# The gating pipeline of a routed FFN, one step deeper

## The diff under test

The logits of a group are turned with `pick` one gate step later, and on TensorE ahead of the next group's logits instead of behind the second half of the hidden layer. Routing, tanh, ranks, places and scatters follow one step later, and so do both tables. Each engine's list has one more gate step at the end.

```diff
             def gate_step(s):                      # GpSimd
-                g = s - 3
+                g = s - 4
...
             def gate_step(s):                      # TensorE, after hidden(s % 2, (0, 1), g_w1)
+                if inside(s - 2, GROUPS):
+                    pe.wait_ge(g_lgT, s - 1)
+                    hold(pe, g_sh, s - 2)
+                    for j in range(GR):
+                        last = nc.tensor.matmul(pX[:, j * E:(j + 1) * E], lgT[:, j * P:(j + 1) * P], pick[:], start=True, stop=True)
+                    last.then_inc(g_pick, 1)
                 if inside(s - 1, GROUPS):          # logits
...
                 if inside(s, GROUPS):
                     hold(pe, g_h, s * KC)
                     hidden(s % 2, (2, 3), g_w1)
-                if inside(s - 1, GROUPS):
-                    pe.wait_ge(g_lgT, s)
-                    hold(pe, g_sh, s - 1)
-                    for j in range(GR):
-                        last = nc.tensor.matmul(pX[:, j * E:(j + 1) * E], lgT[:, j * P:(j + 1) * P], pick[:], start=True, stop=True)
-                    last.then_inc(g_pick, 1)
-                if inside(s - 2, GROUPS):
-                    b = (s - 2) % 2
+                if inside(s - 3, GROUPS):
+                    b = (s - 3) % 2
...
-                    pe.wait_ge(g_oh, s - 1)
-                    hold(pe, g_pos, s - 2)
+                    pe.wait_ge(g_oh, s - 2)
+                    hold(pe, g_pos, s - 3)
...
-            for s in range(3, EARLY + 4):          # TensorE's list
+            for s in range(3, EARLY + 5):
                 gate_step(s)
             table(1)
-            for s in range(EARLY + 4, GROUPS):
+            for s in range(EARLY + 5, GROUPS):
                 gate_step(s)
             step(-1)
             gate_step(GROUPS)
             step(0)
+            gate_step(GROUPS + 1)
             step(1)
-            gate_step(GROUPS + 1)
+            gate_step(GROUPS + 2)
             step(2)
+            step(3)
             table(2)
-            for s in range(3, SGROUPS - 1):
+            for s in range(4, SGROUPS - 1):
                 step(s)
...
-                route, place = inside(s - 2, GROUPS), inside(s - 3, GROUPS)      # VectorE
+                route, place = inside(s - 3, GROUPS), inside(s - 4, GROUPS)
...
             gate_step(GROUPS + 2)                  # VectorE's list
+            gate_step(GROUPS + 3)
             rest()
             step(2)
+            step(3)
             tabled(EARLY_SLOTS, LATE_SLOTS, 2)
```

More of the change, by code:

```diff
@@ L388, in gate_step @@
             def gate_step(s):
-                g = s - 3
-                if s == 3:
+                g = s - 4
+                if s == 4:
                     row_scales(QUADS - 1)
@@ L417, in _ @@
                 step_gnn(s)
-            for s in range(3, GROUPS + 3):
+            for s in range(4, GROUPS + 4):
                 gate_step(s)
@@ L541, in gate_step @@
                     hidden(s % 2, (0, 1), g_w1)
+                if inside(s - 2, GROUPS):
+                    if s == 2:
+                        pe.wait_ge(c_dv, 2)
+                    pe.wait_ge(g_lgT, s - 1)
[3 more added lines that the diff above has]
+                    last.then_inc(g_pick, 1)
                 if inside(s - 1, GROUPS):
@@ L554, in gate_step @@
                     hidden(s % 2, (2, 3), g_w1)
-                if inside(s - 1, GROUPS):
-                    if s == 1:
-                        pe.wait_ge(c_dv, 2)
-                    pe.wait_ge(g_lgT, s)
-                    hold(pe, g_sh, s - 1)
-                    for j in range(GR):
-                        last = nc.tensor.matmul(pX[:, j * E:(j + 1) * E], lgT[:, j * P:(j + 1) * P], pick[:], start=True, stop=True)
-                    last.then_inc(g_pick, 1)
-                if inside(s - 2, GROUPS):
-                    b = (s - 2) % 2
-                    if s == 2:
+                if inside(s - 3, GROUPS):
+                    b = (s - 3) % 2
+                    if s == 3:
                         pe.wait_ge(c_msk, 3)
                         pe.wait_ge(x1_ok, GROUPS)
-                    pe.wait_ge(g_oh, s - 1)
-                    hold(pe, g_pos, s - 2)
+                    pe.wait_ge(g_oh, s - 2)
+                    hold(pe, g_pos, s - 3)
                     nc.tensor.matmul(pF[:, 0:(GR + 1) * E], before[:], oh[:, b, :, :].rearrange("p g e -> p (g e)"),
@@ L767, in gate_step @@
                     nc.scalar.activation(lgT[:], pAG[:], ACT.Identity, bias=bg_col[:, 0:1]).then_inc(g_lgT, 1)
[L768 to L771, removed]
+                if inside(s - 3, GROUPS):
+                    b = (s - 3) % 2
+                    act.wait_ge(g_sh, s - 2)
+                    hold(act, g_prob, s - 4)
                     nc.scalar.activation(th[:, b, :, :], sh[:, b, :, :], ACT.Tanh, scale=0.5).then_inc(g_th, 1)
@@ L792, in _ @@
             gate_step(GROUPS + 1)
-            for s in range(1, SGROUPS):
+            step(1)
+            gate_step(GROUPS + 2)
+            for s in range(2, SGROUPS):
                 step(s)
@@ L974, in gate_step @@
                 stat = s == 2
-                b, d = (s - 2) % 2, (s - 3) % 2
-                n, m, k = (s - 2) * ROUTE, (s - 3) * PLACE, (s - 2) * SOFT
+                b, d = (s - 3) % 2, (s - 4) % 2
+                n, m, k = (s - 3) * ROUTE, (s - 4) * PLACE, (s - 3) * SOFT
                 lg = pX[:, 0:GR * E].rearrange("p (g e) -> p g e", g=GR)
@@ L984, in gate_step @@
                 if route:
-                    dve.wait_ge(g_pick, s - 1)
+                    dve.wait_ge(g_pick, s - 2)
                     red(mx[:, b, :], lg, AX.X, ALU.max).then_inc(g_dve, 1)
                 if place:
-                    dve.wait_ge(g_rk, s - 2)
+                    dve.wait_ge(g_rk, s - 3)
                     tt(rk[:, d, :, :], pF[:, 0:GR * E].rearrange("p (g e) -> p g e", g=GR),
@@ L1006, in gate_step @@
                 if route:
-                    dve.wait_ge(g_sh, s - 1)
+                    dve.wait_ge(g_sh, s - 2)
                     stt(mt[:, b, :, :], sh[:, b, :, :], 0.0, rev[:], ALU.is_ge, ALU.mult).then_inc(g_dve, 1)
@@ L1018, in gate_step @@
                     dve.wait_ge(g_place, m + 3)
-                    nc.vector.tensor_copy(pos[:, s - 3, :], posf[:, d, :]).then_inc(g_pos, 1)
+                    nc.vector.tensor_copy(pos[:, s - 4, :], posf[:, d, :]).then_inc(g_pos, 1)
                 if stat:
@@ L1035, in gate_step @@
                 if route:
-                    dve.wait_ge(g_th, s - 1)
+                    dve.wait_ge(g_th, s - 2)
                     ts(den[:, b, :, :], th[:, b, :, :], -1.0, 1.0, ALU.mult, ALU.add).then_inc(g_pdve, 1)
@@ L1053, in gate_step @@
                     dve.wait_ge(g_pdve, k + 4)
-                    nc.vector.reciprocal(xrow[:, (s - 2) * GR:(s - 1) * GR, PROB], ssum[:, b, :]).then_inc(g_prob, 1)
+                    nc.vector.reciprocal(xrow[:, (s - 3) * GR:(s - 2) * GR, PROB], ssum[:, b, :]).then_inc(g_prob, 1)
                 if place:
-                    dve.wait_ge(g_base, s - 2)
+                    dve.wait_ge(g_base, s - 3)
             def tabled(first, count, nth):
@@ L1194, in _ @@
                 gate_step(s)
-            for s in range(3, EARLY + 3):
+            for s in range(3, EARLY + 4):
                 gate_step(s)
             full_blocks()
-            gate_step(EARLY + 3)
+            gate_step(EARLY + 4)
             tabled(0, EARLY_SLOTS, 1)
-            for s in range(EARLY + 4, GROUPS - 1):
+            for s in range(EARLY + 5, GROUPS - 1):
                 gate_step(s)
@@ L1209, in _ @@
             gate_step(GROUPS + 2)
+            gate_step(GROUPS + 3)
             rest()
             step(2)
+            step(3)
             tabled(EARLY_SLOTS, LATE_SLOTS, 2)
-            for s in range(3, SGROUPS + 1):
+            for s in range(4, SGROUPS + 1):
                 step(s)
```

## The program it belongs to

```python
x = x + gnn(layernorm(x), adj, ...)
xf = layernorm(x).reshape(-1, 128)
H = gelu(xf @ W1 + b1)                        # 128 -> 512
probs = softmax(H @ Wg + bg)                  # 8 experts
assign = argmax(probs)
for e in range(8):
    y = H @ Wd[e] + bd[e]
    out = out + where(assign == e, probs[:, e] * y, 0)
x = x + out
```

## Where the time went without the edit

| | before |
|---|---|
| median of 3 runs | 536.35 us (535.89 to 536.94) |
| profiled execution | 535.93 us, span 534.2 us |
| TensorE (PE) busy | 498.3 us, 93% of the span |
| VectorE (DVE) busy | 382.7 us, 72% |
| ScalarE (ACT) busy | 330.4 us, 62% |
| GpSimd (POOL) busy | 374.6 us, 70% |
| chain that ended last | PE 83%, DVE 8%, ACT 2% |

### One profiled run, no edit

How to read it: one execution, slowest core, us unless ns; L and a number is a source line. 1 busy time by engine, 2 the same in 40 slices (tenths; PEclk the granted TensorE clock), 3 DMA queues, 4 the chain that set the end, 5 groups by cost and what they waited for, 6 DMA issues and landing times.

```text
span 534.2 us, 10170 instructions
## 1 busy us (share of the span) xinstructions
PE 498.3 (93%) x2978; PEld 411.8 (77%) x2978; DVE 382.7 (72%) x1167; ACT 330.4 (62%) x564; POOL 374.6 (70%) x363
## 2 busy tenths in 40 slices
PE   5889999999999999999999999999888999999991
PEld 3668888888888888888777766767577899999880
DVE  3688768788887888878998986767545655555541
ACT  3566896768967779767655877776642444444410
POOL 2379997689979899797766557775744655555672
PEclk9899999999999999999999999999988999999996
DMA  4443463000000000000000001111431322222110
GB/s 125 134 136 109 132 181 83 2 1 0 2 0 2 0 1 2 1 2 0 1 1 1 1 16 51 52 52 56 110 85 58 106 82 78 81 80 69 33 52 0
DMA packets 37187, 26.46 MB, mean 50 GB/s; under 512 B 6012, under 2 KB 33792, under 8 KB 37136
## 3 DMA queue, kind: packets, MB, share of 16 engines
q1 hardware_dynamic: 32016, 17.29, 12.0%
q0 software_dynamic: 4320, 8.53, 4.7%
q10 hardware_dynamic: 800, 0.00, 0.1%
HBM read 16.68 MB, written 9.59 MB: 49 GB/s over the span
## 4 chain that ended last, share of the span: by engine, by line
PE 83%; DVE 8%; ACT 2%; issue 2%; DMA 1%; POOL 1%; SPq 1%; DVEq 0%; POOLq 0%; ACTq 0%
PE bank L427 18%; PE bank L429 17%; PE bank L428 17%; PE bank L603 12%; PE bank L508 4%; PE bank L507 4%; PE bank L478 3%; PE bank L549 3%; DVE xn L838 2%; PE bank L562 2%; PE bank L516 1%; DMA adj_i<-in_adj_dram 1%; PE bank L597 1%; PE bank L465 1%; ACT adj_i L751 1%
## 5 line engine op out<-in xcount | busy, mean ns | idle before, releaser
L751 ACT ACTIVATE adj_i<-bank,b1c 128x512 f32<-128x512 f32 (+1 forms) x136 | 91.2, 684 | 77.5 <-PE bank L429 72.4
L411 POOL DMA_INDIRECT out_dram<-cand,home x71 | 69.9, 984 | 43.3 <-DVE cand L1169 24.4
L400 POOL DMA_INDIRECT sorted_rows<-xrow,pos x64 | 62.2, 972 | 36.1 <-issue 36.1
L350 POOL TENSOR_TENSOR diff<-hT,n_sb 128x512 f32<-128x512 f32 x48 | 76.4, 1592 | 15.6 <-ACT n_sb L694 15.6
L603 PE MATMUL bank<-wd_sb,adj_i 128*128 x568 | 70.4, 281 | 4.4 <-DVE pos L1019 2.3
L603 PEld LDWEIGHTS bank<-wd_sb,adj_i 128*128 128x128 f32 x568 | 67.4, 196 | 6.3 <-issue 6.3
L352 POOL TENSOR_TENSOR diff<-z_sb,diff 128x512 f32<-128x512 f32 x48 | 63.4, 1321 | 3.8
L427 PE MATMUL bank<-ag_hi,wf_hi 128*128 128x512 f32 x144 | 61.0, 424 | 2.4 <-DVE ag_lo L888 2.4
L427 PE MATMUL bank<-hT_hi,w_hi 128*128 128x512 f32 (+1 forms) x136 | 58.7, 431 | 2.1 <-DVE hT_lo L1138 1.7
L427 PE MATMUL bank<-hT_hi,whh_hi 128*128 128x512 f32 x144 | 59.7, 415 | 0.0
L429 PE MATMUL bank<-hT_hi,whh_lo 128*128 128x512 f32 x144 | 57.7, 401 | 0.0
(11 more groups left out here) (167 smaller groups left out, 1150.5 us busy)
## 6 DMA issues: line engine op xcount, KB each, us to landing
adj_i<-sorted_rows SPq DMA_DIRECT2D x71, 66.0 KB
xrow<-in_x_dram SPq DMA_DIRECT2D x16, 256.0 KB, 2.8
adj_i<-in_adj_dram SPq DMA_DIRECT2D x16, 256.0 KB, 3.1
out_dram<-cand,home POOLq DMA_INDIRECT x71
sorted_rows<-xrow,pos POOLq DMA_INDIRECT x64, 2.3
sorted_rows<-padrow SPq DMA_DIRECT2D x9, 66.0 KB
bd_bc<-in_L_ffn_bd_dram SPq DMA_DIRECT2D x1, 512.0 KB
w1raw<-in_L_ffn_W_dram SPq DMA_DIRECT2D x1, 256.0 KB
```

What stands on the lines that cost most here:

```text
L350: nc.gpsimd.tensor_tensor(diff[:, b, :], hT[:, g, :], n_sb[:, b, :], ALU.subtract).then_inc(diff_ok, 1)
L400: nc.gpsimd.indirect_dma_start(out=sorted_rows, out_offset=bass.IndirectOffsetOnAxis(ap=pos[:, g, j:j + 1], axis=0), in_=xrow[:, g * GR + ...
L411: nc.gpsimd.indirect_dma_start(out=h_out, out_offset=bass.IndirectOffsetOnAxis(ap=home[:, s - 1, j:j + 1], axis=0), in_=yo[:, b, j, :], in ...
L751: nc.scalar.activation(HT[:, hb, k, 0:n], HB[k][:, 0:n], ACT.Gelu, bias=b1c[:, k:k + 1]).then_inc(done, 1)
```

## A guess before measuring

The prediction took TensorE to bound the kernel through the gate stage. Seam terms of 1.1, 2.5 and 3.5 us sum to 7.1 us; with 0.9 us for late rows and lower clock that made 544.3 us, range 540.5 to 548.0.

## Timing with the edit

Slower: a run takes 3.1% more time than it did.

The changed kernel takes 552.68 us (median of 8 runs, 550.86 to 554.03) against 535.88 us (8 runs): a ratio of 1.0313, 95% interval 1.0291 to 1.0335. It is 16.7 us slower. The forecast was 544.3 us, with 548.0 us as the upper end.

The account below looks back on a forecast made before the run.

Parts of the forecast that it names:

- The gate stage is TensorE's: Gate stage from 340 us: TensorE waits only three times, so a deeper pipeline removes no steady wait; the seam counts.
- first seam point: Pick of 387.35 us: logits matmuls no longer run ahead of its wait for VectorE's sh, 1.1 us more.
- second point: Between hidden(0) and hidden(1): last pick waits for sh until 396.29 us, plus pick 1.0 and rank 0.2; 2.5 us more.
- third point: Last rank directly behind expert(0): waits about 5.8 us for a one-hot made after VectorE's expert outputs, 3.5 us more.
- The first rows may come late: First table comes a step, 5.4 us, later, so first rows may be late; 0.9 us together with a lower clock.
- A lower clock costs little: Lower clock after the longer stall of TensorE; 0.9 us together with late first rows.
- The three points at the seam: Where gate steps meet first expert steps: added costs of 1.1, 2.5 and 3.5 us, summing to 7.1 us.

## Afterwards

### Why the prediction was wrong

It forecast 544.3 us (540.5 to 548.0) for a kernel that takes 552.68 us. The direction was right and the size wrong: 8 us more were forecast, 16.7 us measured. The main cause of the slowdown is that TensorE stands idle for VectorE for 14.9 instead of 5.9 us between 340 and 450 us, at the picks that were moved forward and at the last rank, and that stretches at half clock follow these waits. Shown by filling: with matmuls that nobody reads put into those waits, the changed kernel took 543.91 us and the kernel before 534.17 us, and in the trace of each the clock was 1.00 from 366 to 430 us. The 9.7 us between them are waiting (in the traces 9.0 us in these waits, the rest in one at the start of the gate steps); the other 7.0 us are clock.

The seam below is the stretch where the last gate steps are mixed with the first expert steps; hidden(n) and expert(n) are the two parts of expert step n on TensorE.

- **The gate stage is TensorE's, so a deeper pipeline has no steady wait to remove, and only the seam counts.** The first half is right: TensorE has no idle wait from 340 us to gate step 13 in either trace. The second half is not. At the start of the gate steps a wait of TensorE grew from 0.31 to 1.14 us, as the first pick that filled it now comes a step later, and gate steps 13 and 15, ahead of TensorE's first expert step, have waits now.
- **At the first seam point, the pick of gate step 16 moves ahead of the logits, which costs 1.1 us.** Right where it was applied. The wait before that pick rose from 1.92 to 2.92 us.
- **The same move inside the gate steps.** This is the first step that failed: it was treated as free away from the seam. In gate step 13 VectorE works the first table's arithmetic, 367.35 to 370.59 us, ahead of the `sh` that the pick waits for. When the pick closed TensorE's gate step that was hidden, with `sh` ready 1.1 us ahead of the pick; in the middle of the step it costs a wait of 2.40 us. With that arithmetic moved behind the `sh` the wait and the low clock after it were gone, and the kernel took 549.8 us. With the pick back behind the second half of the hidden layer, at the same depth and with a second buffer for the logits, the kernel took 543.2 us: the pick's place is 9.5 of the 16.7 us.
- **At the second point, the last pick and a rank ahead of hidden(1) cost 2.5 us.** Half of it is right. 1.2 us were for a longer wait, and it went from 1.67 us (hidden(1)) to 3.06 us (the last pick), 1.4 us more. The other 1.2 us were for the pick and the rank themselves. They take 1.0 us there, 407.01 to 408.02 us, but they are moved from further ahead and not added: both kernels execute 2978 matmuls, as the prediction itself says of them. That term should have been nothing.
- **At the third point, the last rank behind expert(0) costs 3.5 us.** About right: the last rank waits 5.25 us, where expert(1) waited 2.31 us before, 2.9 us more. With the last routing moved ahead of the expert outputs on VectorE, the rank's wait left and a 2.4 us wait for the last positions came back; the kernel took 551.3 us.
- **The first rows may come late, as the first table is a step later.** They did: VectorE waited 0.86 us for them at 385.36 us, and the pick in gate step 15 waited 1.34 us for that and for the normalising behind it. But it is the pick's place again that passes this on: with the pick back behind the hidden layer VectorE waited 2.14 us for the rows, and TensorE had no wait in gate step 15. The term had a share of 0.9 us.
- **A lower clock costs little.** This is the step that failed most in size: it shared those 0.9 us with the late rows. The records show 7.5 us more busy time for the same 2978 matmuls, and the fillers put the clock at 7.0 us. The trace of the kernel before held the warning: behind its 1.92 us wait the hidden matmuls showed 0.63 instead of 0.40 us, and the clock from 388 to 396 us was 0.79. The sum priced every wait by its idle time alone. The Trainium skill, in "TensorE: Matmul & The Clock Gate", section "Part 1: The HAM clock gate", says that the array's clock is gated by how busy TensorE has lately been, between a full and a half rate. The traces here agree, with 1.94 against 1.06 us for the same logits.

The three points at the seam sum to 5.3 us of added waits (1.0 + 1.4 + 2.9), against 7.1 us forecast, of which 1.2 us were moved work. What was missed is 3.7 us of waits in gate steps 13 and 15, of which part of 0.9 us was foreseen, 0.8 us at the start of the gate steps, and 7 us of clock. That the forecast missed by no more than 8.4 us owes something to the 1.2 us that should not have been in it.

### What to carry to other kernels

An instruction moved within one engine's step needs its partner's list read at every step, the odd ones too: arithmetic done once, such as a table, can stand exactly ahead of what is now wanted earlier. Work that is only moved costs nothing by itself where its engine sets the pace; what it costs is the wait that it exposes or no longer fills. Price a wait of TensorE as its idle time plus the half-clock stretch that may follow it; here 9.8 us of added waits brought 7 us of clock. Where the engine that sets the pace does not wait, as in these gate steps, a deeper pipeline had nothing to gain, and it pushed its last steps into the next stage.

### What the runs showed of the hardware

All five waits of the changed kernel from 340 to 450 us, the shortest of 1.34 us, were followed by TensorE at its lower clock level, and two of the three in the kernel before (1.92 and 2.31 us); the third, of 1.67 us, came right behind a low stretch and brought no new one. Earlier waits of the changed kernel brought none: one of 1.76 us that ended at 28.13 us, three of 1.2 us that ended between 264 and 285 us, and the one of 1.14 us at the start of the gate steps all left the clock at 1.00. So the length of a wait alone does not tell whether the clock falls: 1.34 us did it in one place and 1.76 us did not in another. With most of each wait filled, and 0.2 to 0.7 us left idle, it did not fall in the two traces. How much low clock follows a wait is not constant: with one wait taken away the clock stayed full there, but was lower from 380 to 392 us (0.72 where it had been 0.86), and that kernel's four runs spread over 5.1 us, from 546.98 to 552.12 us. Useless matmuls in front of a wait made even the kernel before 1.9 us faster (ratio 0.9969, interval 0.9955 to 0.9982).
